# A transformer block of banded attention and FFN on eight cores: the preparation of the second FFN stage dealt out over the first stage's remaining blocks, and the norms of x moved ten slots forward

**Trace summary.** One profiled execution on the slowest core, in us unless ns is written; L12 is line 12 of the kernel. 1 busy time (PEld: TensorE's weight loads), 2 busy tenths in 40 slices (PEclk: granted clock), 3 DMA queues, 4 the chain that ended last, 5 costly groups with the idle time before them and its releaser, 6 DMA issues.

```text
span 1758.2 us, 29659 instructions; the slowest of 8 cores (1750.2 to 1758.2 us)
## 1 busy us (share of the span) xinstructions
PE 1661.3 (94%) x11588; PEld 746.1 (42%) x11588; DVE 1003.3 (57%) x1619; ACT 713.9 (41%) x1010; POOL 333.9 (19%) x374
## 2 busy tenths in 40 slices
PE   3899999998999999988779999999999999999997
PEld 2344444443444444444334444444444444444443
DVE  3567788887888888988252433524435344352322
ACT  4354667675666666666331321313213132131211
POOL 2033344443444443445200000000000000000000
PEclk9899999999999999999989999999999999999999
DMA  9530346374553522256632342333323333233102
GB/s 225 86 90 13 97 67 131 63 100 88 102 116 73 115 55 67 63 155 199 220 134 78 132 108 92 113 83 132 99 93 120 84 132 92 101 117 88 49 0 84
DMA packets 132323, 178.26 MB, mean 101 GB/s; under 512 B 69088, under 2 KB 101984, under 8 KB 129376
## 3 DMA queue, kind: packets, MB, share of 16 engines
q1 hardware_dynamic: 126528, 136.53, 27.1%
q0 software_dynamic: 5664, 39.85, 11.5%
HBM read 133.36 MB, written 67.11 MB: 114 GB/s over the span
## 4 chain that ended last, share of the span: by engine, by line
PE 86%; DVE 6%; DMA 3%; issue 3%; ACT 2%; SPq 0%; DVEq 0%; ACTq 0%
PE ps L585 25%; PE ps L565 24%; PE ps L546 12%; PE ps L538 6%; PE ps L440 5%; PE ps L503 5%; PE ps L474 4%; PE ps L484 3%; DVE neg_sb L658 2%; DMA cl_sb<-ctx 1%; DMA xnT_sb<-xn_sb 1%; PE ps L518 1%; PE ps L463 1%; DVE neg_sb L661 1%; ACT pT_sb L782 1%
## 5 line engine op out<-in xcount | busy, mean ns | idle before, releaser
L565 PE MATMUL ps<-x2T_sb,w_sb 128*128 128x512 bf16 x1952 | 425.2, 381 | 22.9 <-ACT ha_sb L818 22.9
L782 ACT ACTIVATE pT_sb<-ps 128x1024 bf16<-128x1024 f32 x320 | 327.0, 1022 | 221.7 <-PE ps L484 179.2
L859 POOL TENSOR_TENSOR pT_sb<-pT_sb,masks_sb 128x512 bf16<-128x512 bf16 (+1 forms) x320 | 307.7, 962 | 500.8 <-ACT pT_sb L782 500.7
L658 DVE TENSOR_REDUCE neg_sb<-ps 128x2 f32<-128x1024 f32 x256 | 311.0, 1215 | 92.7 <-PE ps L440 92.4
L565 PEld LDWEIGHTS ps<-x2T_sb,w_sb 128*128 128x128 bf16 x1952 | 191.5, 98 | 255.3 <-ACT ha_sb L818 23.4
L585 PE MATMUL ps<-w2a_sb,hb_sb 128*128 128x512 bf16 x1024 | 226.2, 379 | 0.0
L719 DVE TENSOR_TENSOR f_sb<-ps,b_sb 128x1024 f32<-128x1024 f32 x32 | 39.2, 1224 | 302.2 <-PE ps L585 302.2
L546 PE MATMUL ps<-xnT_sb,wk_sb 128*128 128x512 bf16 x576 | 150.7, 389 | 5.1 <-ACT kT_sb L793 1.7
L538 PE MATMUL ps<-wv_sb,xnT_sb 128*128 128x512 bf16 x576 | 148.5, 385 | 6.8 <-DMA xnT_sb<-xn_sb 4.9
L585 PEld LDWEIGHTS ps<-w2a_sb,hb_sb 128*128 128x128 bf16 x1024 | 100.2, 98 | 120.9
L546 PE MATMUL ps<-xnT_sb,wq_sb 128*128 128x512 bf16 (+1 forms) x576 | 133.4, 358 | 8.3 <-DVE v_sb L690 0.8
(11 more groups left out here) (82 smaller groups left out, 1477.6 us busy)
## 6 DMA issues: line engine op xcount, KB each, us to landing
x_sb<-x SPq DMA_DIRECT2D x64, 512.0 KB, 4.9
ctx<-cx_sb SPq DMA_DIRECT2D x64, 256.0 KB, 2.4
cl_sb<-ctx SPq DMA_DIRECT2D x32, 512.0 KB, 5.5
x<-x_sb SPq DMA_DIRECT2D x32, 512.0 KB, 3.0
xo_sb<-x SPq DMA_DIRECT2D x32, 512.0 KB, 3.9
o<-f_sb SPq DMA_DIRECT2D x32, 512.0 KB, 2.9
w1b<-w POOLq DMA_DIRECT2D x8, 1024.0 KB, 10.1
w2b<-w POOLq DMA_DIRECT2D x8, 1024.0 KB, 9.3
```

The lines of the kernel that those rows point to most:

```text
L565: mm = pe.matmul(ps_h[n % 4], w1[:, ci * 1024 + e8 * 128:ci * 1024 + e8 * 128 + 128], x2T[:, e8 * 512:e8 * 512 + 512], start=(e8 == 0), st ...
L658: v.reduce_max(nb[:, 2 * p:2 * p + 2], ps_S.rearrange("p (h k) -> p h k", h=2), axis=AX, negate=True)._wait_ge(s_S, pair_no(u, p)).then_in ...
L782: a.activation(pT[u % 2][:, 1024 * p:1024 * p + 1024], ps_T, ACT.Exp)._wait_ge(s_T, pair_no(u, p)).then_inc(s_ex, 1)
L859: g.tensor_tensor(part, part, mask, op=ALU.mult)._wait_ge(s_ex, pair_no(u, p)).then_inc(s_mk, 1)
```

**Old kernel.**

| | before |
|---|---|
| time, median of 3 runs | 1758.11 us (1756.64 to 1759.68) |
| the profiled execution | 1759.74 us |
| its span, slowest core (core 0) | 1758.2 us |
| spans of cores 1 to 7 | 1754.1, 1752.4, 1755.7, 1752.8, 1755.0, 1754.3, 1750.2 us |
| busy on core 0: PE, DVE, ACT, POOL | 94%, 57%, 41%, 19% |
| granted TensorE clock, mean of core 0 | 0.986 |
| chain that ended last, by engine | PE 86%, DVE 6%, DMA 3%, issue 3%, ACT 2% |

**Task.**

```python
# B=4, S=8192, E=1024, 16 heads of 64, band |i-j| <= 256, FFN width 4096
a = attn(layernorm(x), Wq, bq, Wk, bk, Wv, bv)      # q = (h @ Wq.T + bq) / 8, and so on
                                                    # scores in a band, softmax, times v
x = x + layernorm(a)
h = relu(layernorm(x) @ W1 + b1)
x = x + layernorm(h @ W2 + b2)
```

**Patch.** In the FFN order, the walk over the places of the 12 early blocks no longer carries any preparation: in the first stage the four parts of the second stage's preparation stand at every fifth of the 20 blocks that remain, instead of at every eighth of all 32 places. The load comes after the first block of five, `a0` to `ax` after the third, and `b0` to `st` after the fifth. Later stages keep eight, with the steps where they were. In the attention, the norm of x and its transposes for the groups from the fourth on (w > 1) stand ten slots (two units) earlier; the loads of x that follow the transposes on the queue move with them, and the projections stay in their slots.

```diff
+            lead = 10 if w > 1 else 0
             for i in range(4):
                 t = 4 * g + i
-                extra[s0 - 26 + 5 * i].append(("l0", t))
-                extra[s0 - 25 + 5 * i].append(("l1", t))
-                extra[s0 - 9 + 2 * i].append(("ap", t))
-                extra[s0 - 7 + 2 * i].append(("tr", t))
-            extra[s0 - 10] += [("rs", BATCH_OF[4 * g]), ("nm", BATCH_OF[4 * g])]
+                extra[s0 - lead - 26 + 5 * i].append(("l0", t))
+                extra[s0 - lead - 25 + 5 * i].append(("l1", t))
+                extra[s0 - lead - 9 + 2 * i].append(("ap", t))
+                extra[s0 - lead - 7 + 2 * i].append(("tr", t))
+            extra[s0 - lead - 10] += [("rs", BATCH_OF[4 * g]), ("nm", BATCH_OF[4 * g])]
...
-            if s + 1 < NST:
-                k = i // 8
-                if i % 8 == 0:
+            step_of, m = (i - len(H_EARLY), 5) if s == 0 else (i, 8)
+            if s + 1 < NST and step_of >= 0:
+                k, r = divmod(step_of, m)
+                if r == 0:
                     order.append(("ld", s + 1, k))
-                if i % 8 == 3:
+                if r == m // 2:
                     order += [(step, s + 1, k) for step in PREP[:4]]
-                if i % 8 == 7:
+                if r == m - 1:
                     order += [(step, s + 1, k) for step in PREP[4:]]
```

**Outcome.** New time over old: 0.9932, so faster.

| | before | after |
|---|---|---|
| time, median of 4 runs | 1758.36 us | 1746.88 us |
| undisturbed executions | 1756.64 to 1759.68 us | 1745.31 to 1747.89 us |
| ratio, 95% interval | | 0.9932, 0.9913 to 0.9952 |
| span of the profiled execution, slowest core | 1758.2 us (core 0) | 1746.4 us (core 1) |
| spans, all eight cores | 1750.2 to 1758.2 us | 1739.5 to 1746.4 us |

The ratio is 12.0 us of 1758.36, with an interval of 8 to 15 us. The busy time did not move (PE 1661.3 us before, 1660.6 after): what went is waiting.

A forecast was written before the change was run, and what follows sets the result against it. The prediction took PE to bound both places, so only its waits could be won: 13.5 us at the FFN's start plus 2.5 us for the transpose wait, 16 us in sum, giving 1742 us, range 1737 to 1748.

The forecast's parts named there:

- the norms: In the attention, ten slots more lead removes core 0's 4.9 us wait for a transpose; worth limited to 2.5 us.
- Seven blocks instead of four ahead of the wait: At the FFN's start, blocks 1 to 3 are evicted before the preparation; PE stops at about 872.2 instead of 867.1.
- PE starts again once the first half of part k=0 is done: First FFN stage: half ends at about 880.9, fourth block's eviction takes 0.75 us, PE restarts at about 881.7, not 890.05.
- The forecast's way to a slower time: Moved transposes collide with the weight casts' transfers, stopping PE in several groups; cl lands later; 1763 us; slower 0.02.
- The slow clock stays: Behind the remaining FFN-start wait of some 9.5 us the clock still falls, costing about 2.6 us.
- The later parts fit in the 8.6 us of five blocks.: In the FFN's first stage, the later parts of the preparation fit in the 8.6 us that five blocks take.
- Sum of the FFN's first stage: The 13 blocks left after the restart end at 906.8, where 920.3 stood: 13.5 us saved.

**Why the prediction was right, and which terms were off.**

The time fell by 12.0 us (ratio 0.9932, 0.9913 to 0.9952), and the main cause is the wait of TensorE at the start of the FFN. Before, it stood 22.9 us on the slowest core, because steps that prepare the second stage (part k=0, its first 128 tokens, and half of part k=1) stood ahead of every eviction of the first stage's blocks on VectorE and ScalarE, and the first of those steps waited for a load, that of the attention's result (cl). In the changed kernel the wait is 10.3 us. With the FFN order changed alone the kernel took 1746.96 us, a ratio of 0.9933 against 0.9932 with both changes: the whole gain lies there. The mechanism was the forecast one; what it had wrong are sizes, the norms' above all.

- **Seven blocks instead of four ahead of the wait.** Forecast: PE stops 12.1 us after its first block instead of 7. Measured: 12.25 us (56 matmuls instead of 32). Right.
- **PE starts again once the first half of part k=0 is done.** Forecast: 21.6 us after the first block, instead of 30.0. Measured: 22.55. The order of events was that of the forecast, and the load landed when it said: on the mean of the eight cores cl was taken up 18.6 us after the first block before and 18.8 after. But the forecast read the load from core 0, where it came earliest of the eight (17.3 us), and so the wait came out at 10.3 us and not 9.5. With all of k=0 put back ahead of the blocks the kernel took 1753.73 us: about 5 us come from half of k=1 no longer being ahead of the evictions, and about 7 from the three blocks that run ahead of k=0 together with the second half of k=0, which now stands behind the eviction that PE waits for. The forecast's way to a slower time, transposes that collide with the weights' transfers and a later cl, did not come about: with the norms moved alone no core waited for a transposed x, and the time was that of before.
- **The slow clock stays.** Forecast: 2.6 us as before. The granted clock was 0.50 (1.2 of 2.4 GHz) in the first 4.9 us of work after the 22.9 us of idleness before; after the 10.3 us it was 0.50 in the first 3.4 us and then 1.00, and the loss was 1.7 us. The Trainium skill ("TensorE: Matmul & The Clock Gate", Part 1) says that the gate knows only half and full rate and falls back to half when PE sits idle; both traces agree, with 0.50 and then 1.00 behind either wait.
- **"The later parts fit in the 8.6 us of five blocks."** Not quite: two waits of 0.5 us stand behind blocks on the slowest core, and up to 2.2 us in all for ScalarE's evictions on two others. The first of the two waits for an eviction that stood behind ScalarE's norm step of part k=1.
- **Sum of the FFN's first stage.** Forecast 13.5 us; measured from the first block to the first W2 matmul 12.4 us on the mean of eight cores (61.6 to 49.2).
- **The norms, the term that failed.** The forecast gave them 2.5 us, because the slowest core of the trace waited 4.9 us for a transposed x (core 6 had 0.4 us of it, the others none) and stood 2.5 us above the next one. With the norms moved alone the ratio was 1.000 (0.999 to 1.001), though no core waited for a transposed x. The step that failed was to take the ranking of the cores in one execution for a fixed one: with the FFN order changed alone another core had that wait, 1.6 us long, without being the slowest. The start of the FFN differs by 4 to 9 us among the cores in each of the traces. In the eleven executions of the kernel before that the experiments' ratios go by, core 2 was the slowest six times, cores 4 and 6 twice each, core 3 once, and core 0, which the forecast took for the last, never. Taking one core's wait away moves the time only if that core is last for that reason in most executions.
- **1742 forecast, 1746.9 measured.** The change was forecast as 16 us and measured as 12.0: of the 4 us between them, 2.5 are the norms and about 1 the terms of the FFN stage; the rest is within the interval of the measurement.

What is left of the wait comes from traffic: without four 1 MB pieces of W2, three of them asked for as the FFN begins and the fourth some 16 us later, cl was taken up 7 to 9 us after the first block instead of 18 to 21, PE's wait shrank to 1.2 us or less (the short ones behind it, up to 3.6 us in all for ScalarE, stayed), and the kernel took 1734.84 us. The Trainium skill ("DMA: Bandwidth & Descriptors", "Issuing engines are not separate DMA queues") says that transfers started from SyncE and from GpSimd share the same DMA engines and interleave; the trace agrees, with a DMA share of 1.02 at 329 GB/s with the pieces and 0.56 at 166 GB/s without. To interleave is not to share evenly: from about 4 to 12 us after the first block on core 1, GpSimd's queue moved 2.31 MB in 314 packets and SyncE's, on which cl waits behind stores in small packets, 0.16 MB in 313. That run leaves the transfers out; whether they can be moved to where they hurt nobody wasn't tried.

**What to carry to other kernels.**

On in-order engines, a step that waits for a load should stand behind the evictions that keep TensorE running, and a loop that skips some of its work should also skip the places where it had spread the work of the next stage, or the steps pile up in front. A short load that the next stage waits for, asked for within 1.5 us of three megabytes that are first used after the 48 us of the stage, and behind stores in small packets, landed no sooner than those megabytes (17.0 us from issue to landing on core 1, theirs 8.3 to 14.8). A wait that one core of eight shows in one execution is priced by repeated timings, not by how far that core is behind the others.

**What was not expected of the hardware.**

In the changed kernel PE of core 1 stopped for 3.05 us in the middle of a run of four matmuls that holds no wait on a semaphore (the timeline of PE from 240 to 275 us):

```profile
267.34 0.81 PE L548 MATMUL ps<-xnT_sb,wk_sb 128*128 128x512 bf16 x3
...
271.19 0.39 PE L548 MATMUL ps<-xnT_sb,wk_sb 128*128 128x512 bf16 x1 [3.05 <-issue]
```

The granted clock behind it fell to a mean of 0.58 over 3.8 us. Such stalls, up to 1.4 us before, up to 1.7 us on other cores after, up to 1.7 with the FFN order alone, up to 1.4 with the norms alone and up to 2.2 in the other two runs, stand on one core and not on another in the same program.

They do not stand just anywhere. Over the eight cores of all six kernels there are 21 of 0.5 us or more between 100 and 860 us, and all are at three places of the program: eleven near 243 us, seven near 268 us (all at the fourth matmul of a projection of k), three near 371 us. Each ended 1.3 to 1.7 us after a 16 KB packet of the queue that the profile calls `instruction` had landed. For the stall above (a packet that starts between 268.8 and 269.8 us), and over the whole span of this core (packets, MB, share):

```profile
q8 instruction: 1, 0.02, 5.7%
...
q8 instruction: 99, 1.62, 0.4%
```

With one such packet per 17.6 us, 21 of 21 is no chance. It fits that TensorE waited there for its next instructions to be loaded; no run tested it, and why some cores wait and others don't stays open.
